# The transposed table of a relational graph layer built one superstep earlier

**Trace summary.** The page is one execution under the profiler, slowest core; times in us unless marked ns, Lnnn a source line. Parts: engine busy times, 40 slices in busy tenths (PEclk is TensorE's granted clock), DMA queues, the critical chain, the costliest instruction groups (busy, mean ns, idle before and its releaser), DMA issues.

```text
span 1855.1 us, 54263 instructions
## 1 busy us (share of the span) xinstructions
PE 1293.8 (70%) x8021; PEld 1188.6 (64%) x8021; DVE 1289.9 (70%) x8514; ACT 1333.1 (72%) x10140; POOL 1386.6 (75%) x1485
## 2 busy tenths in 40 slices
PE   2387777667676676786776866767768677777687
PEld 1376566667666676675666766666657666666676
DVE  6983147677777776776776776767767767677673
ACT  4753328887787777778777777777787777777774
POOL 7777777777777777777777777777777777777774
PEclk9997788888889888897888888989888888788788
DMA  9734734434444434434444444444343444443432
GB/s 332 263 106 140 213 115 117 124 116 117 125 117 117 125 108 126 117 115 125 116 117 125 116 117 125 116 118 120 113 125 116 118 125 116 118 124 109 125 115 76
DMA packets 113717, 239.69 MB, mean 129 GB/s; under 512 B 30013, under 2 KB 64586, under 8 KB 113432
## 3 DMA queue, kind: packets, MB, share of 16 engines
q0 software_dynamic: 70208, 191.76, 35.9%
q1 hardware_dynamic: 41964, 39.07, 6.7%
q10 hardware_dynamic: 1260, 6.40, 0.8%
HBM read 224.31 MB, written 12.81 MB: 128 GB/s over the span
## 4 chain that ended last, share of the span: by engine, by line
POOL 38%; issue 21%; DVE 14%; ACT 10%; PE 7%; DVEq 4%; DMA 2%; ACTq 2%; SPq 1%; POOLq 1%
POOL gath L641 38%; DVE early L1388 7%; PE p_sum L760 4%; ACT early L1004 4%; ACT dstT L1004 3%; DVEq L1373 3%; DVE M L1254 1%; ACTq L996 1%; PE p_out L710 1%; DVE bn_g L1179 1%; DMA early<-h_table 1%; ACT L893 1%; ACT L889 1%; SPq L469 1%; DVE acc L1353 1%
## 5 line engine op out<-in xcount | busy, mean ns | idle before, releaser
L641 POOL DMA_INDIRECT gath<-h_table,src_now x1397 | 1320.8, 945 | 425.8 <-issue 420.6
L760 PE MATMUL p_sum<-M,gath 128*128 128x128 f32 x6400 | 957.0, 319 | 353.7 <-DMA gath<-h_table,src_now 198.6
L760 PEld LDWEIGHTS p_sum<-M,gath 128*128 128x128 f32 x6400 | 924.7, 232 | 386.4 <-issue 277.0
L1004 ACT COPY early<-hT 128x2 f32 x6848 | 671.6, 190 | 190.1 <-issue 188.2
L1388 DVE TENSOR_TENSOR early<-hT,p_wide 128x2 f32<-128x2 f32 x6848 | 518.2, 153 | 41.7 <-issue 39.5
L1353 DVE TENSOR_TENSOR acc<-acc,p_sum 128x256 f32 x269 | 113.2, 421 | 379.5 <-PE p_sum L760 192.2
L1004 ACT COPY dstT<-hT 128x2 f32 x2688 | 262.4, 190 | 100.9 <-issue 100.8
L1254 DVE TENSOR_TENSOR M<-here,p_wide 128x768 f32<-128x768 f32 x269 | 255.4, 950 | 68.5 <-issue 63.6
L710 PE MATMUL p_out<-basis_sb,acc 128*128 128x256 f32 (+1 forms) x784 | 183.6, 389 | 8.4 <-DVE acc L1353 8.4
L710 PEld LDWEIGHTS p_out<-basis_sb,acc 128*128 128x128 f32 (+1 forms) x784 | 152.6, 195 | 33.4 <-issue 10.4
L1240 DVE TENSOR_TENSOR here<-dloc,p_wide 128x192 f32<-128x192 f32 x269 | 93.6, 348 | 3.2
(11 more groups left out here) (114 smaller groups left out, 709.6 us busy)
## 6 DMA issues: line engine op xcount, KB each, us to landing
gath<-h_table SPq DMA_DIRECT2D x2688, 1.0 KB
gath<-h_table,src_now POOLq DMA_INDIRECT x1397
hT<-in_x SPq DMA_DIRECT2D x8, 768.0 KB, 10.5
h_table<-hT ACTq DMA_DIRECT2D x8, 768.0 KB, 7.4
x_nt<-in_x SPq DMA_DIRECT2D x48, 128.0 KB
h_nt<-h_table SPq DMA_DIRECT2D x48, 128.0 KB
early<-h_table SPq DMA_DIRECT2D x48, 128.0 KB, 3.5
out<-y_nt SPq DMA_DIRECT2D x48, 128.0 KB
```

What stands on the lines that cost most here:

```text
L641: pool.indirect_dma_start(to, None, table, bass.IndirectOffsetOnAxis(ap=index, axis=0)).then_inc(semaphore, 16)
L760: last = nc.tensor.matmul(p_sum[j % MS][:, half * P:(half + 1) * P], rows_at(s, j)[:, t, half * P:(half + 1) * P], M[:, j % MS, t, :, :].r ...
L1004: done = nc.scalar.copy(gT[i][:, :, e:e + 1], hT[:, :, bass.ds(at[k], 1)])
```

**Old kernel.**

| what | value |
|---|---|
| median of 3 runs | 1856.26 us (1855.71 to 1857.22) |
| the profiled execution | 1856.87 us, its span 1855.1 us |
| busy share: PE, DVE, ACT, POOL | 70%, 70%, 72%, 75% |
| gathers of GpSimd | 1463, of which 66 in superstep 0 from `x` |
| chain that ended last | POOL 38%, issue 21%, DVE 14%, ACT 10%, PE 7% |
| one group of superstep 0 | statistics on DVE 1.98 + 0.51 us, ReLU on ACT (L1088) 2.98 us |
| write of a chunk of `h_table`, issue to landing | 7.4 us |
| granted TensorE clock, 120 to 140, 160 to 180, 180 to 200 us | 1.00, 0.76, 0.67 |

**Reference program.**

```python
def reference(x, src, dst, edge_type_8, basis, comp, loop_w, h_bias, ln_gamma, ln_beta):
    h = jnp.maximum(_layernorm(x), 0.0)                    # the node features, 6250 x 256
    W = jnp.einsum('rb,bio->rio', comp, basis)             # 8 relations from 4 bases
    h_all = jnp.einsum('ni,rio->nro', h, W)
    msgs = h_all[src, edge_type_8]                         # 206250 edges, sorted by dst
    agg = jax.ops.segment_sum(msgs, dst, num_segments=h.shape[0])
    z = jax.nn.gelu(agg + h @ loop_w + h_bias + h, approximate=False)
    return x + layernorm(z) * ln_gamma + ln_beta
```

**Patch.**

`COL0` goes from 3 to 2, so the build of `hT` moves from superstep 2 to superstep 1 and superstep 2 already takes seven tiles off GpSimd. Groups 9 and 10 of superstep 0 (`DIRECT` and up) are gathered from `h_table`, after a wait for all its writes, and need no statistics, scales or ReLU. All block loads of SyncE stand in superstep 1.

```diff
--- before.py
+++ after.py
@@ -59,8 +59,9 @@
     SETTLED_LAST = 1
     APART = 2
     assert SETTLED_LAST == 1 and LAST_G > 3
-    COL0 = 3
+    COL0 = 2
     BUILD = COL0 - 1
+    DIRECT = SG - 2
     SP_TILE = (8, GT - 1)
     COL_TILES = ((4, 0), (4, 1), (8, GT - 3), (8, GT - 2), (10, GT - 2), (10, GT - 1))
     OFF_POOL = (SP_TILE,) + COL_TILES
@@ -582,7 +583,7 @@
                 list_columns(COL0)
                 for s in range(1, COL0):
                     for k in range(BLOCKS):
-                        if s == (BUILD - 1 if k < STAGES else BUILD):
+                        if s == BUILD:
                             load_block(k)
                     store_and_load(0, s)
                     if s < COL0 - 1:
@@ -644,8 +645,12 @@
 
             pool.wait_ge(s_stage, 2)
             for j in range(SG):
+                if j == DIRECT:
+                    for i in range(XS):
+                        pool.wait_ge(s_hd[i], 16 * len(range(i, NCHUNK, XS)))
+                    pool.wait_ge(s_hr, 16)
                 for t in range(GT):
-                    gather(x, rows_at(0, j)[:, t, :], src_now[:, j * GT + t:j * GT + t + 1], s_gath[j])
+                    gather(x if j < DIRECT else h_table, rows_at(0, j)[:, t, :], src_now[:, j * GT + t:j * GT + t + 1], s_gath[j])
 
             pool.wait_ge(s_flag, 1)
             windows = pool.value_load(flag_i[0:1, 0:1], min_val=0, max_val=1)
@@ -743,7 +748,10 @@
                 g = s * SG + j
                 tiles = tiles_in(groups, j)
                 if isinstance(s, int) and s == 0:
-                    pe.wait_ge(s_rows, j + 1)
+                    if j < DIRECT:
+                        pe.wait_ge(s_rows, j + 1)
+                    else:
+                        pe.wait_ge(s_gath[j], 16 * GT)
                 else:
                     hold(pe, s_gath[j], gathered(s, j))
                     if with_columns(s) and j == SP_TILE[0]:
@@ -812,7 +820,8 @@
                 for j in range(groups):
                     if isinstance(s, int) and s == BUILD:
                         if j == 0:
-                            pe.wait_ge(s_res[1], BUILD - 1)
+                            if BUILD > 1:
+                                pe.wait_ge(s_res[1], BUILD - 1)
                         turn_blocks(batch_of(j))
                     turn_before(s, j)
                     group(s, j, groups)
@@ -1076,8 +1085,8 @@
                 for j in range(GT):
                     act.wait_ge(s_gath[j], 16 * GT)
                 stage(1, 0, GT)
-                for j in range(SG):
-                    if j + 1 < SG:
+                for j in range(DIRECT):
+                    if j + 1 < DIRECT:
                         if j:
                             std_group(j + 1)
                         act.wait_ge(s_bn_g, bn_steps(j + 1) + 4)
@@ -1409,10 +1418,10 @@
                 for j in range(groups):
                     keep_rows(s, j)
                     if first and 0 < j:
-                        if j + 2 < SG:
+                        if j + 2 < DIRECT:
                             row_statistics(j + 2)
-                        if j + 1 < SG:
-                            row_scales(j + 1, bn_steps(min(j + 2, SG - 1)) + (2 if j + 2 < SG else 4))
+                        if j + 1 < DIRECT:
+                            row_scales(j + 1, bn_steps(min(j + 2, DIRECT - 1)) + (2 if j + 2 < DIRECT else 4))
                         flush(s, j - 1, off[j - 1])
                     if j + 2 < groups:
                         make_M(s, j + 2)
```

**Outcome.** The edit cost 0.62% of the run time.

The changed kernel takes 1867.47 us (1865.02 to 1869.48), the kernel before beside it 1856.74 us. The ratio is 1.0062, with a 95% interval of 1.0050 to 1.0074: 9 to 14 us slower.

What follows compares the result with a forecast made beforehand. The prediction took GpSimd to bound the kernel, at 1.25 us per gather. Seven gathers less (-8.8 us) and waits behind the build (+13.5 us) summed to +4.7 us, 1861 us, range 1852 to 1872.

Steps and rivals of the forecast that it cites:

- Seven gathers less save 8.8 us: Superstep 2: GpSimd issues 59 gathers instead of 66, 7 x 1.25 = 8.8 us less on the path setting the end.
- The wait for `h_table` ahead of group 9 of superstep 0 is free: Superstep 0: group 9 begins at 72.1 us, the last h_table write was issued at 61.0, so the wait costs nothing.
- TensorE ends superstep 0 at 118.6 us, and group 4 of the build 171 to 180 us: TensorE, supersteps 0 and 1: without two groups' norm and ReLU superstep 0 ends about 118.6 us; group 4 at 171 to 180.
- The forecast wait of 13.5 us (9 to 17): Superstep 1: GpSimd waits for buffers of groups 3 and 4 that TensorE still needs; 9 to 17 us lost, +13.5 in the sum.
- Later waits have room: First superstep with columns: group 3 ended 62 us after the build's group 4, GpSimd asks 69 us after; no loss counted.
- The sum, +4.7 us: Whole kernel: -8.8 us for fewer gathers plus 13.5 us of waiting, giving 1861 us; slower had chance 0.60.
- The other side: Five batches of blocks turn faster at full clock, stall 4 us, time 1851.5 us; no own chance, faster had 0.15.

**Why the prediction was right, and where it was short.**

- **The main cause of the outcome.** The kernel became 0.6% slower, 1867.5 us against 1856.7. The build of the transposed table, moved into superstep 1, keeps TensorE from the groups whose buffers GpSimd needs next. GpSimd, which paces all groups and had never waited longer than the 0.30 us ahead of every gather, now waits 10.0 and 4.7 us at groups 9 and 10 of superstep 1. With only 10 of the 49 blocks built, all else as changed, the kernel took 1846.2 us instead of 1867.5; with the early build alone, columns beginning where they had, it took 1874.5 us against 1856.7 before.
- **Seven gathers less save 8.8 us.** Right. With ten blocks, where nothing waits, the last gather began 8.7 us sooner than before; the step from the early build alone to the early build with the columns was worth 7.0 us (1874.5 to 1867.5 us).
- **The wait for `h_table` ahead of group 9 of superstep 0 is free.** Right: the gather at 72.0 us has the same 0.30 us before it as all others.
- **TensorE ends superstep 0 at 118.6 us, and group 4 of the build 171 to 180 us.** Right: 118.6 and 175.9 us. The forecast wait of 13.5 us (9 to 17) at groups 9 and 10 was 14.7 us in the profiled execution. (The forecast's own times, 171 to 180 us against 162.1, give 9 to 18.)
- **Why the same build cost nothing a superstep later.** There TensorE had ended superstep 1 at 174.3 us, only 4.7 us after GpSimd had begun superstep 2, and GpSimd had 67.5 us of gathers before group 9. Group 4 ended at 235.2 us, 9.4 us before GpSimd's pitch brought it to group 10. The rows of the kernel before are these, of GpSimd and of TensorE:

```profile
169.59 0.94 POOL L641 DMA_INDIRECT gath<-h_table,src_now  x1 [0.30 <-issue]
```

```profile
171.41 2.92 PE L760 MATMUL p_sum<-M,gath 128*128 128x128 f32 x24 [1.34 <-DMA gath<-h_table,src_now]
```

  In the changed kernel superstep 0 ends 31.5 us after GpSimd has left it, since norm and ReLU stand ahead of its groups. When the norm of six groups was left out, and superstep 0 so ended 14.8 us sooner, GpSimd's waits fell from 16.0 to 12.2 us and the time by 7.4 us to 1860.1 (the profiled executions differ by 3.0), as the build itself grew from 57.5 to 64.1 us.
- **"Later waits have room."** This step failed in its size. It looked at one later wait, for the buffer of group 3 of superstep 2, and that one held (group 3 ended 58 us after group 4 of the build, GpSimd asked 69 us after by the forecast). It put at nothing the staging of indices by ScalarE, where 1.3 us were lost at superstep 3. How near the other waits stood shows when each batch of blocks is turned after its group of superstep 1 and not before it: the waits at groups 9 and 10 fell from 14.7 to 4.8 us, but 11.2 us appeared at group 3 of superstep 2, 4.2 us at the staging of superstep 3 and 1.6 us elsewhere, 21.8 us in all against 16.0. With the staging moved ahead as well the time was 1866.8 us, and the wait had gone on to groups 3 and 4 of superstep 3. That the time with the batches behind their groups was 1867.8 us, as without, is partly luck: the last gather began 5.8 us later, but only 20.1 us passed from there to the end instead of 23.7.
- **The sum, +4.7 us, against +10.7 us measured.** The mis-sized terms are: the stall 14.7 instead of 13.5, the staging 1.3 instead of nothing, and 1.0 us more from the last gather to the end (23.7 us against 22.7), a stretch that the forecast took as fixed. That is the 8.2 us of the two profiled spans. In that stretch the chain that ends last runs through TensorE's matmuls, and in the 16 us before the last gather its granted clock was 0.89 before and 0.79 in the changed kernel. The last 2.5 us is the distance of the median from the profiled execution (1865.02 us), and no trace here shows where it is. So the direction came out for the reason given, and the size is less than half of what was measured.
- **The other side, that full clock would shrink the stall to 4 us,** did not come: the granted clock in the build was 0.79, where it had been 0.75 in the build before. The Trainium skill, "TensorE: Matmul & The Clock Gate", section "Part 1: The HAM clock gate", says that "the default state is throttled, and activity releases the throttle"; the trace agrees, with 1.00 in the 6 us before the build, when TensorE was never idle, and 0.78 from 118.4 to 150 us, in the build, when it waited for loads and copies between turns. With ten blocks, of which only two stand ahead of each group, the stretch from 118 to 150 us had 1.00. The condition of the other side, a build of 49 blocks at full clock, was not met. Nor was the build less bound by its loads: TensorE waited 9.4 us for them and 7.7 us for ScalarE's copies, against 9.5 and 8.3 in the build before.

**What to carry to other kernels.**

When an engine that never waits sets the time, price a move of other work by the slack of every wait of that engine, at the new place and for two or three periods behind it, and not by the work's own length. One-off work belongs where its neighbours have caught up; put next to a stage that is late already, it takes from the pacing engine what it used to take from slack. And where a delay sits in the pipeline behind that engine, clearing the wait that is seen first can move it to the next one: sum all the waits of the pacing engine, look whether its last item moved, and look whether the end moved with it.

**What the runs showed of the hardware.**

- The build's length is not a constant of its work. The same 49 blocks and five groups took 61.0 us in superstep 2 of the kernel before, 57.5 us in the changed kernel, and 64.1 us when it began 14.8 us sooner, at mean granted clocks of 0.75, 0.79 and 0.71. TensorE was busy for 42.8, 40.0 and 44.6 us of it. A group of 24 matmuls took 2.9 us at full clock, and up to 5.4 us during the build, which fits the lower level of 1.2 GHz against 2.4.
- The stretch from the last gather to the end goes with TensorE's clock just before it. Where the granted clock in the 16 us before the last gather was 1.00 (ten blocks; batches after their groups; the same with the staging first), it took 20.5, 20.1 and 20.2 us. At 0.79 to 0.80 (the changed kernel, the early build alone, superstep 0 without the norm of six groups) it took 23.7, 23.5 and 24.4 us, and in the kernel before, at 0.89, 22.7 us. What sets the clock there was not tested.
- The changed kernel and those with the full build in superstep 1 spread by 2.6 to 7.5 us over their runs, the kernel before by 4.0 us over 13 runs (1854.11 to 1858.06), and the kernel with ten blocks by 0.6 us over four (1845.74 to 1846.29). What makes the difference was not tested.
- GpSimd's pitch of 1.25 us for a gather did not change with anything behind it: 945 ns and 0.30 us at 189 GB/s of DMA traffic as at 111. The rows of the last gather of superstep 1 in the kernel before had landed 2.8 us after its start at 168.34 us, 1.8 us after its end (its chain, from the landing to the group that waited for it):

```profile
168.34 2.77 DMA gath<-h_table,src_now
171.12 0.29 issue
171.41 2.93 PE p_sum L760 x24
```

  The Trainium skill, "Perfetto Trace Analysis", section "DMA Instruction — SWDGE (GPSIMD)", says that for such a DMA the profiler's end is that of generating the descriptors, not of moving the data; the trace agrees, as the data landed after the instruction's end.
